# A pre-norm transformer layer on eight cores: TensorE's filling products before and behind x tile 0, placed by statistics and normalisation

## The diff under test

Eight fills of 128 columns stand at the start in place of eleven. Then TensorE waits for the statistics of tile 0 and does five fills of 64 columns, waits for tile 0's reciprocal deviation and does one more. Two more stand behind the transposes of tile 0's second part.

```diff
-FIRST_FILL = 11
+FIRST_FILL = 8
+STATS_FILL = 5
...
+            def fill(n, cols):
+                for _ in range(n):
+                    mm(ps[:, FILL_BANK, 0:cols], ones[:], ones[:, 0:cols], start=True, stop=True)
+
             def keep_busy():
 
-                for _ in range(FIRST_FILL):
-                    mm(ps[:, FILL_BANK, 0:P], ones[:], ones[:], start=True, stop=True)
+                fill(FIRST_FILL, P)
+                pe.wait_ge(stats_ready, 1)
+                fill(STATS_FILL, P // 2)
+                pe.wait_ge(rstd_ready, 1)
+                fill(1, P // 2)
 
             def x_transposed(n, part):
...
                 i.then_inc(xT_ps, 1)
+                if (n, part) == (0, XPARTS[0] - 1):
+                    assert FILL_BANK not in BANKS[("x", 0)]
+                    fill(2, P // 2)
```

## What the kernel has to compute

```python
# x: (4, 512, 512) f32; 32 heads of 16
x = x + attn(layernorm(x), Wq, bq, Wk, bk, Wv, bv, Wo, bo)   # causal softmax
x = x + ffn(layernorm(x), w_gate, w_up, w_down)

def bitlinear(x, w):
    scale = mean(abs(w))
    q = round(clip(w / (scale + 1e-5), -1, 1))
    return x @ (q * scale).T
# ffn: bitlinear(bitlinear(h, gate) * bitlinear(h, up), down)
```

## Where the time went without the edit

| what | value |
|---|---|
| time, median of 3 | 129.17 us (129.12 to 129.51) |
| the profiled execution: its own time | 129.41 us |
| its span, slowest core (core 0) | 127.6 us |
| spans of all cores | 125.2 to 127.6 us |
| core 6: span, mean granted clock | 127.5 us, 0.986 |
| core 4: span, mean granted clock | 125.8 us, 1.000 |
| TensorE busy, share of the span | 121.5 us, 95% |
| share of TensorE in the chain that ended last | 91% |

### Its profile

The page is one execution under the profiler, slowest core; times in us unless marked ns, Lnnn a source line. Parts: engine busy times, 40 slices in busy tenths (PEclk is TensorE's granted clock), DMA queues, the critical chain, the costliest instruction groups (busy, mean ns, idle before and its releaser), DMA issues.

```text
span 127.6 us, 3932 instructions; the slowest of 8 cores (125.2 to 127.6 us)
## 1 busy us (share of the span) xinstructions
PE 121.5 (95%) x1590; PEld 96.8 (76%) x1590; DVE 75.4 (59%) x253; ACT 74.7 (59%) x116; POOL 55.5 (44%) x106
## 2 busy tenths in 40 slices
PE   6879999999999999999999999999999999999991
PEld 6759878975798858588785765867987667799980
DVE  0450097738898489897595966599930544221241
ACT  4031304249998996999858697581669437144500
POOL 7320031008000199962996656950139578030530
PEclk9986999999999999999999999999999999999999
DMA  4699999999999999200000000000000000000022
GB/s 89 189 293 292 345 303 314 311 324 321 328 291 278 209 336 360 69 5 0 0 5 0 8 0 5 0 5 5 0 5 0 0 5 0 0 5 0 0 83 87
DMA packets 6321, 15.53 MB, mean 122 GB/s; under 512 B 576, under 2 KB 832, under 8 KB 6304
## 3 DMA queue, kind: packets, MB, share of 16 engines
q1 hardware_dynamic: 6304, 15.29, 38.9%
HBM read 14.76 MB, written 0.52 MB: 120 GB/s over the span
## 4 chain that ended last, share of the span: by engine, by line
PE 91%; DMA 3%; DVE 2%; issue 1%; ACT 1%; POOL 0%
PE ps L943 16%; PE ps L840 13%; PE ps L853 11%; PE ps L886 10%; PE ps L868 10%; PE ps L957 8%; PE ps L905 7%; PE ps L824 6%; PE ps L922 6%; DMA xa<-in_x0c 3%; PE ps L810 2%; PE ps L875 1%; PE ps L930 1%; ACT probs L550 1%; DVE xa L621 1%
## 5 line engine op out<-in xcount | busy, mean ns | idle before, releaser
L644 DVE CUSTOM_DVE_ANT_0 ps<-ps,future 128x256 f32<-128x256 f32 (+1 forms) x64 | 33.4, 593 | 6.4 <-PE ps L868 6.4
L550 ACT ACTIVATE probs<-ps 128x896 f32<-128x896 f32 (+1 forms) x24 | 19.9, 879 | 8.8 <-PE ps L886 8.7
L840 PE MATMUL ps<-xT,wk_sb 128*128 128x256 f32 (+1 forms) x72 | 19.2, 381 | 0.0
L853 PE MATMUL ps<-wv_sb,xT 128*128 128x256 f32 x64 | 16.7, 386 | 0.0
L840 PEld LDWEIGHTS ps<-xT,wk_sb 128*128 128x128 f32 x72 | 12.6, 207 | 4.1 <-issue 3.3
L511 POOL TENSOR_TENSOR il<-inter,ih 128x256 f16<-128x256 f32 (+1 forms) x12 | 7.6, 630 | 18.0 <-ACT ih L590 17.7
L886 PEld LDWEIGHTS ps<-q_sb,k_sb 32*128 32x128 f32 x384 | 11.9, 186 | 3.0 <-ACT probs L550 1.7
L868 PE MATMUL ps<-k_sb,q_sb 32*128 32x256 f32 (+1 forms) x128 | 13.6, 516 | 0.3 <-issue 0.2
L886 PE MATMUL ps<-q_sb,k_sb 32*128 32x128 f32 (+1 forms) x384 | 13.4, 276 | 0.3
L853 PEld LDWEIGHTS ps<-wv_sb,xT 128*128 128x128 f32 x64 | 11.6, 190 | 2.4 <-ACT probs L550 0.4
L943 PE MATMUL ps<-x2h,tg 128*128 128x128 f16 (+1 forms) x88 | 12.2, 219 | 0.0
(11 more groups left out here) (82 smaller groups left out, 234.3 us busy)
## 6 DMA issues: line engine op xcount, KB each, us to landing
wg_sb<-in_wg SPq DMA_DIRECT2D x4, 688.0 KB, 14.2
wu_sb<-in_wu SPq DMA_DIRECT2D x4, 688.0 KB, 21.2
wd_sb<-in_wd SPq DMA_DIRECT2D x5, 512.0 KB, 16.1
wk_sb<-in_wk SPq DMA_DIRECT2D x4, 256.0 KB, 8.5
wq_sb<-in_wq SPq DMA_DIRECT2D x4, 256.0 KB, 9.2
wo_sb<-in_wo SPq DMA_DIRECT2D x1, 1024.0 KB, 20.6
xa<-in_xk SPq DMA_DIRECT2D x3, 256.0 KB, 8.2
wv_sb<-in_wv SPq DMA_DIRECT2D x2, 256.0 KB, 7.2
```

Of the source, the lines that this page charges most:

```text
L550: act.activation(probs[qt][t % PROBS[qt]][:, 2 * n:2 * n + 2, 0:cols], pair, ACT.Exp, scale=HD ** -0.5).then_inc(exp_done[qt], 1)
L644: dve.tensor_tensor_reduce(out=part, in0=part, in1=future[:, lo:L], scale=1.0, scalar=NEG, op0=ALU.add, op1=ALU.max, accum_out=mx[blk % 2] ...
L840: i = mm(place(("k", half, n), 0, LQ)[:, lo:hi], wk_sb[:, n, P * c:P * c + P], xT[:, c, LQ * half + lo:LQ * half + hi], start=(c == 0), st ...
L853: i = mm(place(("v", late, n), 0, HF), xT[:, c, P * at:P * at + P], wv_sb[:, half, c, :], start=(c == 0), stop=(c == NC - 1))
```

## Forecast, written ahead of the run

TensorE was taken as bounded by x tile 0's arrival, then itself. The slowest core goes from 127.6 to 127.0 + 0.2 = 127.2 us, or about 126.5; mean gain 0.8 takes 129.17 to 128.4 us, range 127.7 to 129.4.

## Measured

Change in run time: +1.5%.

The changed kernel took 130.99 us (median of 14 runs, 129.66 to 132.1). Beside it the kernel before took 129.12 us (median of 14, 127.64 to 129.85). The ratio is 1.0154, 95% interval 1.0104 to 1.0204: slower, by about 2 us, with 130.99 us above the range that was given. The ratio leaves out every execution more than 1.5% above the fastest of its kernel, three of the 14 on each side here.

What follows compares the result with a forecast made beforehand.

Steps and rivals of the forecast that it cites:

- TensorE waits for x tile 0 and then bounds itself to the end: Whole kernel: x tile 0's arrival bounds TensorE first, then TensorE itself; core 0 idles 1.40 us before its first transpose.
- A fall of the clock behind the idle stretch costs 1.37 us on the core that has it: First transpose to first value product: core 0 takes 6.68 us, full-clock core 4 takes 5.31; half clock costs 1.37 us.
- The eight fills end at 4.5 us, and a gap of 1.0 us opens before the statistics: Start of core 0: first fills end at about 4.5 us, statistics at 5.53, leaving a gap of about 1.0 us.
- The half-width passes cover the idle stretch, and the clock falls more seldom: Before the first transpose: new fills leave about 0.3 us of the old idle; idle lies earlier, in pieces, so fewer falls.
- Ten half-width passes take 1.1 us, less at full clock: Fills after tile 0's statistics: ten half-width passes claimed to last 1.1 us, less at full clock.
- The two fills behind the transposes cost 0.2 us at full clock: Between tile 0's transposes and first key product: four half-width passes, partly under ScalarE's copy, cost 0.2 us at full clock.
- The strongest other way: thin fills behind a new gap keep the clock low on late cores, 129.5 us: At the start: gap and thin fills keep clock low or falling, fills add 0.2 to 0.4 us; slower by over 0.3%: 0.14.

## Review

### Why the change made the kernel slower and the prediction missed

The prediction was 128.4 us (127.7 to 129.4), and the kernel took 130.99 us. The main cause is the width of the new fills. At the half level (1.2 GHz), in which TensorE starts, a pass of 64 columns takes as long as one of 128 (0.213 us), so the same time stays filled with half the columns, and on part of the cores the clock then rises late. (Estimate: a 128-column pass keeps the array at work for at most its 0.213 us, so a 64-column one for at most half of that. That this idle half is what holds the clock back is argued; the runs show the effect of the width.) With the new fills made 128 columns wide, in the same places behind the same waits, the kernel took 128.81 us, 0.998 of before (0.994 to 1.002), instead of 1.0154; with the eleven fills of the kernel before made 64 columns wide and nothing else changed it took 130.51 us, 1.013 of before (1.007 to 1.019). One end stays open. The full-width version has executions that its ratio leaves out: one of 147.14 us, with four cores' clock at 0.82 to 0.84, and three of 130.18 to 131.27 us with 7 cores at 127.2 us or later and no mean clock below 0.997. So 3 of its 11 executions without the 147.14 us one had late cores, against 14 of 14 of the changed kernel and 1 of 23 of the kernel before, and what made them late is not known.

- *TensorE waits for x tile 0 and then bounds itself to the end.* Right. In the profiled execution after the change a core that reached its first value product 3.67 us later than another (15.21 against 11.54) also ended 3.9 us later (129.2 against 125.3).
- *A fall of the clock behind the idle stretch costs 1.37 us on the core that has it.* Right in size: in 22 compared executions of the kernel before, the nine with such a core had a median of 129.37 us and the other thirteen 128.07. But it happened in nine of 22 and not in all, on 9 of 176 cores. The one profiled execution had two such cores.
- *The eight fills end at 4.5 us, and a gap of 1.0 us opens before the statistics.* Right in kind, too large in size. By the spacing of passes the fills ended at 4.68 us. On three of the eight profiled cores the statistics were done by then; on the other five a gap of 0.15 to 0.51 us opened, on the slowest core from 4.68 to 5.04. The core with the widest rose at 5.1 us and ended at 126.0. Without the wait for the statistics, thus with no gap, the kernel took 1.007 of before (1.003 to 1.011), and still 22 of 72 cores had a span of 127.2 us or more at a mean clock above 0.99.
- *The half-width passes cover the idle stretch, and the clock falls more seldom.* This is the step that failed. It counted time covered and not the columns in it, and its sum held a term for the fall of the clock and none for a late rise. In the changed kernel the mean clock was below 0.99, the sign of a fall, on 4 of 88 cores, about as often as before (9 of 176); 29 of 88 ended at 127.2 us or later with a mean clock above 0.99, and on each of the eleven such cores that were traced, in the changed kernel and four variants, the rise came at about 10 us or later. On the slowest core of the profiled execution the half level lasted to 13.2 us, and in the trace of before to 6.2 at most.
- *Ten half-width passes take 1.1 us, less at full clock.* This term was mis-sized: it gave a half-width pass half of the 0.213 us at the half level. Width made no difference at either level: 0.213 us at the half level, 0.11 at full. On the slowest core the twelve passes took 2.6 us (5.04 to 7.66), and the first transpose began 1.2 us after the tile's first part was normalised (7.66 against 6.49).
- *The two fills behind the transposes cost 0.2 us at full clock.* Right in size: from first transpose to first key product four of the six early cores that waited for no weights took 1.16 to 1.18 us (the others 0.95 and 1.27), against 0.95 to 0.97 without these fills. On a late core about 0.4 us: 1.60 us, against 1.20 with them left out. In the time it is not separated: without them the kernel took 130.09 us, 1.012 of before (1.005 to 1.019).
- *The strongest other way: thin fills behind a new gap keep the clock low on late cores, 129.5 us.* This is nearest to what happened, and right in part. The clock did stay low behind thin fills, but the thin fills alone do it, also without a gap and on cores where x was early. It put slower by over 0.3% at a chance of 0.14, and its price was too small: 0.2 to 0.4 us for the fills, where the slowest core paid 1.03 us for fills that ran on and 2.04 us at the slow pace behind them, against an early core of the same execution.

The Trainium skill, "TensorE: Matmul & The Clock Gate", Part 1: The HAM clock gate, says that "the default state is throttled, and activity releases the throttle". The traces agree: on every core the first passes are 0.213 us apart and later ones 0.11. The Trainium skill says in the same part that the warm-up is a budget of time and not a number of matmuls. The run with eleven thin fills differs there: it filled the same stretch from 1.11 to about 5.9 us, with as many passes, and no core had left the half level at its first transpose, where with full-width fills all eight had by 6.2 us. The measurement decides: here the same time in half-width passes was not enough. The Trainium skill, same title, section Back-to-back issue gap, says that in a stream of weight loads and matmuls both set the spacing. The rows agree: a 64-column pass with a 128-column load is no shorter than a 128-column pass.

Even at full width, 128 columns in place of 64, the new fills gained nothing that could be measured. In the eleven executions without the 147.14 us one no core's mean clock was below 0.99, and a fall was worth about 1.3 us in nine of 22 executions of the kernel before. But the eight compared runs had a median of 128.42 us, 0.35 above the 128.07 of the kernel before where no core's clock fell, and on three of the eight profiled cores the fills held the first transpose back to 7.13 or 7.14 us, though the tile's first part was normalised at 5.74 to 6.03. That these fills are the whole of the 0.35 us was not tried, and with none on 88 cores the end of the falls is likely rather than shown.

### What to carry to other kernels

Give a product that only keeps TensorE awake the full width. In this kernel, with a weight load of 128 columns before each pass, halving the columns saved no time at either clock level, and the clock then rose late on some cores. Before moving such fills, look at when each core's passes go from 0.213 to 0.11 us apart, on all cores and not on the slowest alone, and count them at the slow pace. When a profile shows an event on two cores of eight, ask in how many executions it happens before its price is taken off the median.

### What the runs showed of the hardware

- The granted clock in the profile read 1.00 on a core whose passes were 0.213 us apart from the first one to about 13 us; in these views the low level at the start is visible in the spacing only.
- In f32 and at the half level, passes of 64 and of 128 columns with the same 128-column weight load were both 0.213 us apart; at full clock both were 0.11.
- Where the clock rose was different on each core: in the trace of before from 4.0 to 6.2 us, with the same fills from 1.11 us on. With those fills 64 columns wide it rose between about 9 and 14 us.
